# A projection in float32r: each factor split into a rounded part and the rest, three products

### What is the reference?

```python
y = layernorm(x)                                  # 8192 rows of 256
q1, q2, k1, k2 = y @ Wq1, y @ Wq2, y @ Wk1, y @ Wk2   # 256 x 256 each
v = y @ Wv                                        # 256 x 512, float32
# later, in the feed-forward layer
scale = max(mean(abs(w)), 1e-8)
w_t = clip(round(w / scale), -1, 1)
w = w + (w_t - w)
```

### What does the change do?

The normalized inputs and the weights are each kept as a float32r-rounded part (`xh`, `wqk`, `wv`, written by ScalarE) and what is left (`xl`, `wql`, `wvl`, written by VectorE). Each product becomes high x high, low weight x high input and high weight x low input (the two cross terms in either order), summed in PSUM by float32r matmuls. The middle bf16 part is written by ScalarE. VectorE's low part of a tile comes after the first subtraction of the next tile; statistics and normalization of the next group are parted. The ternary weights are made in eight pieces of 128 x 512, one after each of the normalizing factors of groups 2 to 9. The loops are written out.

```diff
 # prepare
+            act.wait_ge(C["s_qkv"], 32)
+            nc.scalar.activation(C["wqk"][:].bitcast(F32R), qkf[:], ACT.Copy).then_inc(rounded, 1)
+            act.wait_ge(centre, 3)
+            nc.scalar.activation(C["wv"][:].bitcast(F32R), vf[:], ACT.Copy).then_inc(rounded, 1)
...
+            v.wait_ge(rounded, 1)
+            v.tensor_tensor(C["wql"][:].bitcast(F32R), qkf[:], C["wqk"][:], ALU.subtract).then_inc(centre, 1)
+            v.wait_ge(rounded, 2)
+            v.tensor_tensor(C["wvl"][:].bitcast(F32R), vf[:], C["wv"][:], ALU.subtract).then_inc(centre, 1)
 # project, GpSimd: ternary(n, q) now on a quarter of the columns
-            rstd_of(0)
-            for g in range(1, G):
+            for g in range(G):
                 rstd_of(g)
-                if g in (2, 4):
-                    ternary(g // 2 - 1)
+                if 2 <= g < 2 + 2 * TQ:
+                    ternary((g - 2) // TQ, (g - 2) % TQ)
 # VectorE
-                    v.tensor_tensor(rest[:, n % 2], qk[n % 4][:], pt[:, n % 4, 0], ALU.subtract).then_inc(qk_split, 1)
-                    v.wait_ge(qk_split, g * NQ + n + 1 + 4)
-                    sp_.link(v.tensor_copy(pt[:, n % 4, 1], rest[:, n % 2]))
-                    v.tensor_tensor(pt[:, n % 4, 2], rest[:, n % 2], pt[:, n % 4, 1], ALU.subtract).then_inc(parts_ready, 1)
+            def x_rest(g):
+                for c in range(EC):
+                    v.wait_ge(xh_ready, g * EC + c + 1)
+                    v.tensor_tensor(xl[:, g % 2, c].bitcast(F32R), tp[c][:], xh[:, g % 2, c], ALU.subtract).then_inc(xl_ready, 1)
+            def rest_of(k):
+                v.wait_ge(hi_ready, k + 1)
+                if k >= 4:
+                    v.wait_ge(parts_ready, k - 3)
+                v.tensor_tensor(rest[:, k % 4], qk[k % 4][:], pt[:, k % 4, 0], ALU.subtract).then_inc(qk_split, 1)
+            def low_of(k):
+                v.wait_ge(mid_ready, k + 1)
+                v.tensor_tensor(pt[:, k % 4, 2], rest[:, k % 4], pt[:, k % 4, 1], ALU.subtract).then_inc(parts_ready, 1)
...
+                    rest_of(k)
+                    if k:
+                        low_of(k - 1)
+                    if n == 1 and g + 1 < G:
+                        pre(g + 1)
+                    if n == 3 and g + 1 < G:
+                        norm(g + 1)
+                if g + 1 < G:
+                    x_rest(g + 1)
 # ScalarE
+            def high_of(k):
+                act.wait_ge(qk_ready, k + 1)
+                if k >= 4:
+                    act.wait_ge(part_stored[k % 4], 16 * (k // 4))
+                act.activation(pt[:, k % 4, 0], qk[k % 4][:], ACT.Copy).then_inc(hi_ready, 1)
+            def mid_of(k):
+                act.wait_ge(qk_split, k + 1)
+                act.activation(pt[:, k % 4, 1], rest[:, k % 4], ACT.Copy).then_inc(mid_ready, 1)
...
+                    high_of(k)
+                    if n:
+                        mid_of(k - 1)
+                mid_of(g * NQ + NQ - 1)
+                if g + 1 < G:
+                    xt_copy(g + 1)
                 # then the four evictions of the values, as before
 # TensorE: tiles, transposes of the next group, values, in the order of before
+                pe.wait_ge(xl_ready, (g + 1) * EC)
...
+                    for one, (a, b) in enumerate(((0, 0), (1, 0), (0, 1))):
+                        for c in range(EC):
+                            w = (C["wqk"], C["wql"])[a][:, n // EC, c, n % EC * P:(n % EC + 1) * P]
+                            ins = nc.tensor.matmul(qk[n % 4][:], w.bitcast(F32R), xs[b][:, c].bitcast(F32R),
+                                                   start=(one == 0 and c == 0), stop=(one == 2 and c == EC - 1))
...
+                    for one, (a, b) in enumerate(((0, 0), (0, 1), (1, 0))):
+                        for c in range(EC):
+                            w = (C["wv"], C["wvl"])[a][:, c]
+                            ins = nc.tensor.matmul(vp[t % 2][:], xs[b][:, c, t * P:(t + 1) * P].bitcast(F32R), w.bitcast(F32R),
+                                                   start=(one == 0 and c == 0), stop=(one == 2 and c == EC - 1))
```

More of the change, by code:

```diff
@@ L162, in prepare @@
         wmean = t.sb("wmean", [P, EC * H])
-        centre = t.sem("centre")
+        centre, rounded = t.sem("centre"), t.sem("rounded")
+        qkf, vf = t.sb("qkf", [P, MATS, EC, E]), t.sb("vf", [P, EC, H * VD])
         fsum = t.sb("fsum", [P, EC])
@@ L169, in _ @@
         def _(sp):
-            sp.dma_start(C["wqk"][:], I["wqk"].rearrange("m (c p) n -> p m c n", p=P)).then_inc(C["s_qkv"], 16)
-            sp.dma_start(C["wv"][:], I["Wv"].rearrange("(c p) n -> p c n", p=P)).then_inc(C["s_qkv"], 16)
+            sp.dma_start(qkf[:], I["wqk"].rearrange("m (c p) n -> p m c n", p=P)).then_inc(C["s_qkv"], 16)
+            sp.dma_start(vf[:], I["Wv"].rearrange("(c p) n -> p c n", p=P)).then_inc(C["s_qkv"], 16)
             sp.dma_start(C["w1t"][:], I["w1t"].rearrange("(c p) n -> p c n", p=P)).then_inc(wload, 16)
@@ L220, in _ @@
             v.wait_ge(C["s_qkv"], 32)
-            wv = C["wv"][:].rearrange("p c (h v) -> p (c h) v", h=H)
+            wv = vf[:].rearrange("p c (h v) -> p (c h) v", h=H)
             v.tensor_reduce(wmean[:], wv, AX.X, ALU.add).then_inc(centre, 1)
@@ L226, in _ @@
             v.tensor_tensor(wv, wv, bcast(wmean[:].unsqueeze(2), [P, EC * H, VD]), ALU.subtract).then_inc(centre, 1)
+            v.wait_ge(centre, 3)
+            v.wait_ge(rounded, 1)
+            v.tensor_tensor(C["wql"][:].bitcast(F32R), qkf[:], C["wqk"][:], ALU.subtract).then_inc(centre, 1)
+            v.wait_ge(rounded, 2)
+            v.tensor_tensor(C["wvl"][:].bitcast(F32R), vf[:], C["wv"][:], ALU.subtract).then_inc(centre, 1)
             v.wait_ge(wload, 32)
@@ L289, in project @@
         xn = m.sb("xn", [P, GT, E])
-        xt = m.sb("xt", [P, 2, EC, GN])
+        xh, xl = m.sb("xh", [P, 2, EC, GN]), m.sb("xl", [P, 2, EC, GN])
         stats, mv, var, rstd = m.sb("stats", [P, GT, 6]), m.sb("mv", [P, GT, 2]), m.sb("var", [P, GT]), m.sb("rstd", [P, GT])
         pt = m.sb("pt", [P, 4, 3, GN], BF16)
-        rest = m.sb("rest", [P, 2, GN])
+        rest = m.sb("rest", [P, 4, GN])
         vs = m.sb("vs", [P, 2, H, GT, VC])
-        neg, wt = m.sb("neg", [P, EC * FF]), m.sb("wt", [P, EC * FF])
+        TQ = 4
+        TW = EC * FF // TQ
+        neg, wt = m.sb("neg", [P, TW]), m.sb("wt", [P, TW])
         tern_steps = m.sem("tern_steps")
@@ L300, in project @@
         x_loaded, part_stored, v_stored = m.sems("x_loaded", 2), m.sems("part_stored", 4), m.sems("v_stored", 2)
[L301 to L304, removed]
+        (stat, var_ready, rstd_ready, xn_ready, tp_ready, xh_ready, xl_ready, qk_ready, qk_split, hi_ready, mid_ready,
+         parts_ready, v_ready, v_copied, ones_set) = (m.sem(n) for n in (
+             "stat", "var_ready", "rstd_ready", "xn_ready", "tp_ready", "xh_ready", "xl_ready", "qk_ready", "qk_split",
+             "hi_ready", "mid_ready", "parts_ready", "v_ready", "v_copied", "ones_set"))
         NQ = MATS * EC
+        NT = G * NQ
         xg = x_in.rearrange("(g t p) e -> g p t e", p=P, t=GT)
@@ L314, in _ @@
             for g in range(2):
-                sp.dma_start(x[:, g], at(xg, g)).then_inc(x_loaded[g], 16)
-            def body(g, i, r, left):
-                if left >= 2:
+                sp.dma_start(x[:, g], xg[g]).then_inc(x_loaded[g], 16)
+            for g in range(G):
+                if g + 2 < G:
                     sp.wait_ge(xn_ready, g + 1)
-                    sp.dma_start(x[:, r], at(xg, g + 2)).then_inc(x_loaded[r], 16)
+                    sp.dma_start(x[:, g % 2], xg[g + 2]).then_inc(x_loaded[g % 2], 16)
                 for n in range(NQ):
                     sp.wait_ge(parts_ready, g * NQ + n + 1)
[L323 to L333, removed]
+                    sp.dma_start(pg[g // GB, g % GB, n // EC, n % EC], pt[:, n % 4]).then_inc(part_stored[n % 4], 16)
+                sp.wait_ge(v_copied, g * GT + GT)
+                sp.dma_start(vg[g // GB, g % GB], vs[:, g % 2].rearrange("p h t v -> p h (t v)")).then_inc(v_stored[g % 2], 16)
             for n in range(4):
-                sp.wait_ge(part_stored[n], 16 * (G * NQ // 4 + 1))
+                sp.wait_ge(part_stored[n], 16 * (NT // 4))
             for r in range(2):
-                sp.wait_ge(v_stored[r], 16 * (G // 2 + 1))
+                sp.wait_ge(v_stored[r], 16 * (G // 2))
         @block.gpsimd
@@ L345, in rstd_of, with ternary @@
                 nc.gpsimd.tensor_tensor(rstd[:], var[:], C["neghalf"][:, 0:GT], ALU.pow).then_inc(rstd_ready, 1)
-            def ternary(n):
-                w, exact = (C[k][:].rearrange("p c n -> p (c n)") for k in (("w1t", "w1r"), ("w2t", "w2r"))[n])
+            def ternary(n, q):
+                w, exact = (C[k][:].rearrange("p c n -> p (c n)")[:, q * TW:(q + 1) * TW] for k in (("w1t", "w1r"), ("w2t", "w2r"))[n])
                 done = Chain(pool, tern_steps)
-                done.n = 5 * n
```

(85 more changed lines are left out.)

### What did one profiled run look like?

One profiled execution on the slowest core, in us unless ns is written; L12 is line 12 of the kernel. 1 busy time (PEld: TensorE's weight loads), 2 busy tenths in 40 slices (PEclk: granted clock), 3 DMA queues, 4 the chain that ended last, 5 costly groups with the idle time before them and its releaser, 6 DMA issues. The chain is left out here.

```text
span 4055.6 us, 67162 instructions
## 1 busy us (share of the span) xinstructions
PE 3528.3 (87%) x21718; PEld 1954.4 (48%) x21718; DVE 3105.8 (77%) x7317; ACT 2197.6 (54%) x4595; POOL 1348.0 (33%) x2211
## 2 busy tenths in 40 slices
PE   5799699999999999999999948999699878969950
PEld 2344244444444444444444427888344435647740
DVE  6877689999999999999999726787477776843348
ACT  1233177777777777777777727777101105624432
POOL 2200133333333333333333344553000004546642
PEclk9899799999999999999999969999799988979985
DMA  3566733444343434343443122221411004334458
GB/s 124 183 208 206 140 68 72 77 74 75 74 75 75 74 76 74 76 74 76 74 76 74 30 63 73 77 75 42 133 42 38 24 31 139 102 122 150 155 168 256
DMA packets 358135, 390.04 MB, mean 96 GB/s; under 512 B 52336, under 2 KB 274416, under 8 KB 357808
## 3 DMA queue, kind: packets, MB, share of 16 engines
q1 hardware_dynamic: 344080, 348.21, 35.8%
q0 software_dynamic: 13728, 37.77, 2.6%
HBM read 229.17 MB, written 155.05 MB: 95 GB/s over the span
## 5 line engine op out<-in xcount | busy, mean ns | idle before, releaser
L728 DVE TENSOR_REDUCE att_mcol<-att_ring 128x1 f32<-128x512 f32 (+3 forms) x3072 | 1483.2, 547 | 153.1 <-PE att_ring L591 107.6
L675 ACT ACTIVATE att_p<-att_st 128x512 f32<-128x512 f32 (+3 forms) x3072 | 1329.9, 492 | 497.2 <-PE att_st L613 482.6
L613 PE MATMUL att_st<-att_ops 99*128 99x512 bf16 (+3 forms) x3072 | 915.0, 328 | 5.5 <-ACT att_p L675 4.0
L588 PE MATMUL att_ring<-att_ops 96*128 96x512 bf16 (+3 forms) x3072 | 879.7, 332 | 45.0 <-DMA att_va<-values 25.1
L625 PE MATMUL att_pv<-att_p,att_va 128*32 128x512 f32 (+3 forms) x6144 | 604.3, 495 | 2.7 <-POOL att_p L717 2.5
L717 POOL TENSOR_SCALAR_AFFINE_SELECT att_p<-att_p 128x512 f32<-128x512 f32 x512 | 321.6, 634 | 709.9 <-ACT att_p L675 709.9
L613 PEld LDWEIGHTS att_st<-att_ops 99*128 99x128 bf16 x3072 | 284.7, 98 | 452.7 <-ACT att_p L675 283.7
L591 PE MATMUL att_ring<-c_mask,c_identb 128*128 128x128 bf16 x2048 | 434.8, 222 | 0.0
L588 PEld LDWEIGHTS att_ring<-att_ops 96*128 96x128 bf16 x3072 | 296.8, 98 | 230.7 <-DVE att_mcol L728 103.0
L625 PEld LDWEIGHTS att_pv<-att_p,att_va 128*32 128x32 f32 x6144 | 146.0, 108 | 272.2 <-ACT att_p L675 141.0
L692 POOL TENSOR_TENSOR att_ofin<-att_o 128x124 f32<-128x124 f32 x256 | 110.1, 451 | 464.0 <-DVE att_o L766 464.0
(11 more groups left out here) (257 smaller groups left out, 5775.4 us busy)
## 6 DMA issues: line engine op xcount, KB each, us to landing
att_ops<-parts SPq DMA_DIRECT2D x1536, 64.0 KB, 3.4
parts<-prj_pt SPq DMA_DIRECT2D x128, 384.0 KB, 2.7
moe_work<-moe_rows SPq DMA_DIRECT2D x79, 260.0 KB
values<-prj_vs SPq DMA_DIRECT2D x16, 1024.0 KB, 5.8
att_va<-values SPq DMA_DIRECT2D x64, 256.0 KB, 3.9
heads<-att_ofin SPq DMA_DIRECT2D x64, 256.0 KB, 2.3
ffn_os<-heads SPq DMA_DIRECT2D x16, 1024.0 KB, 7.1
moe_work<-x SPq DMA_DIRECT2D x32, 512.0 KB, 7.5
```

Source lines behind the costliest of these rows:

```text
L588: ins = nc.tensor.matmul(ring[k % NB][:, 0:w], ops[0:KR, s, a, mp, i * P:(i + 1) * P], ops[0:KR, s, a, 2 + mp, c * GN:c * GN + w], start=T ...
L613: nc.tensor.matmul(stp[(t * NST + n) % NS][:, off:GN], ops[:, s, a, 2 + mp, j * P:(j + 1) * P], ops[:, s, a, mp, half * GN + off:(half + 1 ...
L675: act.activation(pr[:, g % R, b, off:GN], stp[(t * NST + n) % NS][:, off:GN], ACT.Exp, scale=SCALE).then_inc(exp_done, 1)
L728: v.tensor_reduce(mcol[:, t % 2, c, col:col + 1], ring[k % NB][:, 0:min(GN, (i + 1) * P - c * GN)], AX.X, ALU.max).then_inc(ring_read, 1)
```

### How long did it take before?

| | |
|---|---|
| median of three runs | 4059.99 us |
| profiled execution | 4057.36 us, span 4055.6 us |
| TensorE busy, 50 to 200 us | 114.1 us of 150, granted clock 0.86 to 0.90 |
| TensorE busy, 200 to 400 us | 195.1 us of 200, granted clock 1.00 |
| VectorE busy, 200 to 400 us | 153.7 us of 200 |
| DMA share, 200 to 400 us | 0.61 to 0.68 |
| eviction of a 128 x 512 tile by ScalarE (L413) | 597 ns mean |
| store of one tile's three parts (384 KB) | 2.7 us median from issue to landing |
| the ten GpSimd instructions of the ternary weights (L352 to L356) | 4.5 to 5.6 us each |

### Did it help?

Change in run time: +0.49%.

The changed kernel takes 4079.39 us (median of eight runs, 4078.03 to 4083.90), the kernel before 4060.76 us in the same comparison: a ratio of 1.0049, 95% interval 1.0038 to 1.0060, so 0.5% slower, which is small but clear of the spread of the runs. The forecast was 4064 us, with slower as the likeliest outcome at a chance of 0.38, and the time lies in its range. The profiled execution of the changed kernel took 4088.38 us, 9 us over its median, and that of before 3 us under its own; differences between the two traces are therefore about 12 us larger than those of the medians.

A forecast was written before the change was run, and what follows sets the result against it. It took TensorE as the bound before, and afterwards a chain over VectorE and ScalarE of 22 to about 22.8 us a group. Groups +10 us, ternary pieces -10, weights +4: net +4 us, 4064 us, range 4030 to 4092.

The forecast's parts named there:

- TensorE's load falls, and comes back as waits: Projection: float32r takes 3.4 us a group off TensorE, 22.2 to about 18.8, but this returns as waiting.
- The wait for the stores: Projection's evictions wait for the store four tiles earlier, 2.7 us to land: about 22.8 us a group, 10 us slower.
- the order of the work: Projection group: VectorE's subtractions 13.9 us, then ScalarE's copies, evictions and value tiles 8 with semaphores: 22 us.
- The ternary pieces: Ternary weights in eight pieces beside the projection: 26 us of delay in place of 36, so 10 us saved.
- the price of a piece: Each of eight ternary pieces sits right on a VectorE normalization and adds about 3.2 us.
- The weights' preparation: Ahead of the projection, rounding and subtracting the weights adds about 4 us.
- The sum: Whole kernel: 10 us slower groups, 10 us saved by the pieces, 4 us for weights: net +4 us.
- The sign: Whole kernel: slower likeliest at 0.38, against faster 0.36 and same 0.26.

### Why was the prediction right, and where its terms were off?

**The main cause.** The change takes the load off TensorE but leaves it waiting: 104.5 us in 16 groups, 6.5 us a group, for ScalarE to evict value tiles. Those evictions stand, in ScalarE's order, behind the split of the group's last query or key tile and the copies of the next inputs, and that split is late because evictions wait for the stores of four part buffers to land. With the first two value evictions moved ahead of the last middle part and the input copies the kernel took 4020.32 us, with eight part buffers 4024.23 us, with both 3963.99 us, against 4079.39 us for the change and about 4060 us before. With both, TensorE's wait for the evictions is gone and a group takes 18.0 us in place of 26.6. What hides most of this loss is the cut of the ternary weights into pieces, which alone made the kernel 32 us faster.

**TensorE's load falls, and comes back as waits: right.** The forecast took 0.23 us for a float32r matmul of 512 columns and 18.8 us of TensorE's work in a group. In the projection two matmuls started every 0.46 us; 72 x 0.228 us plus 0.85 us of transposes is 17.3 us; the forecast had taken 2.2 us for the transposes. The wait was named at the right place, the third value tile behind ScalarE's copies.

**The wait for the stores was the mis-sized term.** The forecast gave a group 22 us from the order of the work (13.9 us from VectorE's first to its last subtraction, 8 from there to the next group's first) and 0.8 us more where an eviction waits for the store of four tiles earlier, taking the store at its usual 2.7 us to land. Measured, a group took 27.4 us while the ternary pieces ran and 26.6 behind them. In one of the former (254.33 to 281.65 us) the first stretch took 17.9 us, 3.8 of which VectorE stood waiting for evictions that themselves waited for stores, and the second 9.4, part of it at TensorE's lower clock. With eight buffers no such wait was left, and a group took 23.9 and 20.2 us: the wait, with what it brings behind it, is worth 3.5 to 6.4 us a group, four to eight times the term. The usual landing time does not hold at the start of a group. There SyncE issues, one after the other, the last tile's parts (384 KB), the values (1 MB) and an input load (512 KB, 2.6 us to issue), and only then the first tile's store: ready at 257.0 us, issued at 259.2, its buffer usable at 265.3. With the values' store and the load issued behind the fourth part store instead, ScalarE's longest wait for a store fell from 5.7 to 2.3 us, the group to 22.9 us, the kernel to 4024.23 us. So with bytes and buffers unchanged, what stood ahead of the store made the long wait; of ScalarE's waiting in all, 60.5 of 114.9 us stayed, and with eight buffers all of it went. Which of the two transfers counts for more was not tried. The Trainium skill says in DMA: Bandwidth & Descriptors, Queues, rings and completion order, that each DMA engine takes descriptors in ring order; that run agrees with it.

**The clock was left out of the sum.** From 200 to 400 us the granted clock was 0.84, against 1.00 before. The matmuls behind the wait, 7.42 us long in one group, took 1.05 us for two in place of 0.62, and were 0.43 us apart in place of 0.23: the lower of the two levels, 1.2 GHz. The two value tiles and the way to the next group's first matmul took 4.85 us in a late group (431.85 to 436.70), and 4.3 and 5.1 in two others, against 2.7 us for two such tiles with the wait gone, so about 2.1 us a group. So 17.3 + 6.5 + 2.1 = 25.9 us of the 26.6. No run changed the clock alone; with both links of the chain shortened it was back at 1.00. The Trainium skill (TensorE: Matmul & The Clock Gate, The HAM clock gate) says that the throttled state is the default and activity releases it; the traces agree, in that the slow matmuls stand right behind the wait.

**The ternary pieces were sized wrong the other way.** The forecast took the 36 us that TensorE idled as the cost before, had each of eight pieces hold up a normalization by 3.2 us, 26 us in all, and so a saving of only 10. With the pieces alone the kernel took 4031.47 us against 4063.48, 32 us less. By the stores of values, the two blocks of before cost 39.6 us (the four groups beside them took 128.6 us, where four at the later 22.24 us take 89.0), and the eight pieces 6.6 us (the eight groups beside them took 184.6, where eight at 22.24 take 177.9): 0.8 us a piece. Before, one normalizing instruction took up to 5.56 us beside GpSimd instructions of 4.5 to 5.6 us; beside the pieces, whose GpSimd instructions take 1.3 to 1.9 us, the longest took 0.79 us, and the mean fell from 859 to 488 ns. The step that failed is the price of a piece: a normalization is held for less than the GpSimd instruction beside it lasts, and for less than a quarter of the delay of before. Why it shrinks by more than the length stays open.

**The weights' preparation was sized too high.** The forecast charged 4 us; the first query matmul starts 0.5 us later than before. ScalarE's rounding ran beside VectorE's mean of the values' weights, and VectorE's two subtractions fell mostly into time in which it had waited 2.88 us for the ternary weights to load. After all of this VectorE still stood 4.49 us waiting for the first input rows (4.35 before), so little of it can have lain on the path; the 0.5 us come with TensorE's wait of 1.41 us for the first inputs' low parts, which the kernel before does not make.

**The sum.** The last store of values was issued at 432.6 us before, at 397.8 with the pieces alone and at 461.0 with the whole change. So the pieces won 35 us, and the rest of the change lost 63: about 4.4 us in each of the first fourteen groups and 2 us in the last two together. That makes 28 us; the medians differ by only 19, the profiled execution of the change being 9 us over its median. The forecast had -10 for the pieces, and +10 and +4 for the rest. The sign was right, but the waits were short by some 50 us and the pieces by 25. That these errors have opposite signs, and left the time in the range, was luck.

### What carries over to other kernels?

When a tuned engine is relieved, follow the next group's first instruction back through every queue, SyncE's included: a small store that frees a buffer must not stand behind a large transfer that nobody waits for. Put the eviction that feeds the next matmuls ahead of work with slack, and test the links of such a chain singly and together: the early evictions gave 59 us, the buffers 55, both 115. A change made of parts can hide a gain inside a loss; running one part alone showed 32 us won and about 50 lost.

### What did the runs show of the hardware?

- From 50 to 200 us, beside GpSimd's long instructions, VectorE's normalization went from 408 to 1851 ns on average, and its low parts (two inputs in SBUF) from 693 to 902 ns, while the subtraction with one input in PSUM stayed at 684 ns. The Trainium skill (GPSIMD Engine Reference, Key points) names contention with VectorE's instructions in a two-port mode or with two SBUF inputs; the last two rows agree, and no row shows the mode of the first. That cutting GpSimd's instructions to a quarter removed most of the delay (5.56 us at the longest before, 0.79 beside the pieces), rather than spread it, was not expected.
- In the changed kernel a 512 KB load, issued right behind the 1 MB store of the values, held SyncE for 2.5 to 2.6 us, while a part store of 384 KB took 0.36 us; this too delays what is behind. In the kernel before the same load took 1.0 to 2.2 us.
- A float32r matmul of 512 columns started every 0.228 us at the full clock, and a float32 one took two records of 0.435 us: three float32r products cost TensorE 0.68 us where one in float32 costs 0.87.
